# Start, quantising and last expert layer of a four-layer gated transformer: orders changed, unread products added at two waits

## The diff under test

Six edits. The context and layer 0's pack are loaded ahead of the constants, and VectorE does the weight sums and its copies of constants while it would otherwise wait. ScalarE loads its table of exponential and logarithm before its first wait. Quantising folds the factor 127 into the step that clips the maximum and leaves the other scale for after the rounding. The logits of each batch are issued as that batch's y is there, into another PSUM bank; half the token transposes come before the expert counts and half behind. Before the first expert tile TensorE does 8 products that nobody reads, and 22 more behind the last expert product; each is a 128x512 bf16 product.

```diff
-            sp.dma_start(cst[:], const).then_inc(loaded["const"], 16)
             sp.dma_start(call[:], ctxT).then_inc(loaded["ctx"], 16)
             sp.dma_start(wt["l0"][:], packs["l0"]).then_inc(loaded["l0"], 16)
+            sp.dma_start(cst[:], const).then_inc(loaded["const"], 16)
...
+            def routed3(n):
+                if n == 0:
+                    pe.wait_ge(*SCALAR["l3f scores", 3])
+                pe.wait_ge(*VECTOR["l3g aff", n])
+                for i in range(4 * n, 4 * n + 4):
+                    mm = pe.matmul(PSB[0][:, E3 * i:E3 * i + E3], y_of(n)[:, 128 * (i % 4):128 * (i % 4) + 128], w["Wg"],
+                                   start=True, stop=True)
+                if n == 3:
+                    mm.then_inc(*TENSOR.did("moe logits"))
...
                 project(i)
                 if i < 2:
                     score(i + 2)
+                else:
+                    routed3(i - 2)
             centred2(3)
+            routed3(2)
             meaned2(3)
-            for n in range(B):
-                pe.wait_ge(*VECTOR["l3g aff", n])
-            for i in range(16):
-                mm = pe.matmul(PSB[7][:, E3 * i:E3 * i + E3], y_of(i // 4)[:, 128 * (i % 4):128 * (i % 4) + 128], w["Wg"],
-                               start=True, stop=True)
-            mm.then_inc(*TENSOR.did("moe logits"))
-            for n in range(B):
+            routed3(3)
+            def token_rows(n):
                 for i in range(4):
-                    mm = pe.transpose(PSB[n][:, 128 * i:128 * i + 128], y_of(n)[:, 128 * i:128 * i + 128], ident)
+                    mm = pe.transpose(PSB[n or 4][:, 128 * i:128 * i + 128], y_of(n)[:, 128 * i:128 * i + 128], ident)
                 mm.then_inc(*TENSOR.did("moe tokens", n))
             pe.transpose(PSB[5][0:E3, 0:128], w["b2"], ident).then_inc(*TENSOR.did("moe b2"))
+            token_rows(0)
+            token_rows(1)
             pe.wait_ge(*VECTOR["moe hot"])
...
+            token_rows(2)
+            token_rows(3)
             pe.wait_ge(loaded["w2"], 16)
...
+            pe.wait_ge(scattered, 16 * 16)
+            unread(PSB[7], 8)
             turn_group(0)
...
                     down(k - 2)
+            unread(PSB[2], 22)
...
+            exp_set()
             act.wait_ge(loaded["const"], 16)
...
-                chain(v.tensor_scalar(am, am, EPS, None, ALU.max))
+                chain(v.tensor_scalar(am, am, EPS, 1.0 / 127.0, ALU.max, ALU.mult))
                 chain(v.reciprocal(inv, am))
-                v.tensor_scalar(inv, inv, 127.0, None, ALU.mult).then_inc(*VECTOR.did())
-                v.tensor_scalar(am, am, mw, 1.0 / 127.0, ALU.mult, ALU.mult).then_inc(*VECTOR.did())
...
+                v.tensor_scalar(am, am, mw, None, ALU.mult).then_inc(*VECTOR.did("l0f scale", at, u))
...
-            v.wait_ge(loaded["const"], 16)
-            v.tensor_copy(identb[:], K["ident"])
             v.wait_ge(loaded["l0"], 16)
             for a, w in enumerate((W["l0"]["w1T"], W["l0"]["w2T"])):
                 v.tensor_reduce(wabs[:, a:a + 1], w, AX.X, ALU.add, apply_absolute_value=True)\
                     .then_inc(*VECTOR.did("wabs", a))
+            v.wait_ge(loaded["const"], 16)
+            v.tensor_copy(identb[:], K["ident"])
+            v.tensor_copy(minus[:], K["minus"])
+            chain(v.memset(spare[:, 512:768], 0.0))
+            v.tensor_copy(beyond[:], K["past"])
+            v.tensor_copy(beforeb[:], K["before"])
+            v.tensor_copy(onesb[:], K["ones"])
             v.wait_ge(*TENSOR["wsum", 1])
...
-            v.tensor_copy(minus[:], K["minus"])
-            chain(v.memset(spare[:, 512:768], 0.0))
-            v.tensor_copy(beyond[:], K["past"])
-            v.tensor_copy(beforeb[:], K["before"])
-            v.tensor_copy(onesb[:], K["ones"])
```

More of the change, by code:

```diff
@@ L1975, in _ @@
                 A(flat[:, 2048 + ROW * 4 * n:2048 + ROW * (4 * n + whole)].rearrange("p (t r) -> p t r", r=ROW)[:, :, 0:128],
-                  PSB[n][:, 0:128 * whole].rearrange("p (t r) -> p t r", r=128), ACT.Identity)\
+                  PSB[n or 4][:, 0:128 * whole].rearrange("p (t r) -> p t r", r=128), ACT.Identity)\
                     .then_inc(*SCALAR.did("moe tokens", n))
@@ L2302, in quantise @@
                 chain(v.tensor_reduce(am, src, AX.X, ALU.max, apply_absolute_value=True))
-                chain(v.tensor_scalar(am, am, EPS, None, ALU.max))
+                chain(v.tensor_scalar(am, am, EPS, 1.0 / 127.0, ALU.max, ALU.mult))
                 chain(v.reciprocal(inv, am))
-                v.tensor_scalar(inv, inv, 127.0, None, ALU.mult).then_inc(*VECTOR.did())
-                v.tensor_scalar(am, am, mw, 1.0 / 127.0, ALU.mult, ALU.mult).then_inc(*VECTOR.did())
                 VECTOR.table["l0f inverse", at, u] = VECTOR.n
[L2308 to L2313, removed]
+                if not (at == 60 and u == 0):
+                    for i in range(4):
+                        last = v.tensor_scalar(src[:, i, :], src[:, i, :], inv[:, i:i + 1], MAGIC, ALU.mult, ALU.add)
+                    last.then_inc(*VECTOR.did("l0f rounded", at, u))
+                v.tensor_scalar(am, am, mw, None, ALU.mult).then_inc(*VECTOR.did("l0f scale", at, u))
                 if u:
@@ L2717, in _ @@
             v.wait_ge(*TENSOR["moe logits"])
-            chain(v.tensor_copy(table(0), PSB[7][:, 0:128]))
+            chain(v.tensor_copy(table(0), PSB[0][:, 0:128]))
             chain(v.tensor_reduce(best, lg, AX.X, ALU.max))
```

## What the kernel has to compute

```python
# each layer: x = x + tanh(g) * cross_attention(layernorm(x), ctx);  x = x + tanh(g) * ffn(layernorm(x))
# layer 0 ffn, a linear layer with quantised activations and weights
def act_quant(x):
    scale = 127.0 / jnp.clip(jnp.max(jnp.abs(x), axis=-1, keepdims=True), EPS, None)
    return jnp.clip(jnp.round(x * scale), -128.0, 127.0), scale
def qlinear(x, w, b):
    xq, sx = act_quant(x)
    wq, sw = weight_quant(w)
    return jnp.einsum('bsd,hd->bsh', xq, wq) / (sx * sw) + b
...
# layer 3 ffn
y = _layer_norm(x + _mha(x, Wqkv, bqkv, Wo, bo), g1, be1)
# _moe(y): logits = y @ Wg.T; idx = argmax(logits)
#          out[token] = relu(y @ W1[idx] + b1[idx]) @ W2[idx] + b2[idx]
z = _layer_norm(y + _moe(y, Wg, W1, b1, W2, b2), g2, be2)
```

## Where the time went without the edit

| what | value |
|---|---|
| median of three runs (each: 1722.56, 1711.97, 1721.43) | 1721.43 us |
| profiled execution, its own time | 1725.82 us |
| its span | 1724.0 us |
| TensorE busy | 1498.8 us, 87% |
| VectorE busy | 869.3 us, 50% |
| ScalarE busy | 744.3 us, 43% |
| mean granted TensorE clock | 0.934 |
| chain that ended last, by engine | PE 79%, DVE 10%, ACT 7% |
| five VectorE copies and two clears behind the context norm, before the first turn | 19.78 to 20.77 us |
| first row maximum of quantising ends; first rounding starts | 89.26 us; 90.04 us |
| last matmul of the attention's projection ends; norm's centring starts | 1586.76 us; 1587.59 us |
| scatter done; first expert tiles there | 1631.3 us; 1635.08 us |
| last expert product ends; answers back in token order | 1694.5 us; 1702.16 us |

### One profiled run, no edit

The page is one execution under the profiler, slowest core; times in us unless marked ns, Lnnn a source line. Parts: engine busy times, 40 slices in busy tenths (PEclk is TensorE's granted clock), DMA queues, the critical chain, the costliest instruction groups (busy, mean ns, idle before and its releaser), DMA issues.

```text
span 1724.0 us, 21952 instructions
## 1 busy us (share of the span) xinstructions
PE 1498.8 (87%) x8790; PEld 670.3 (39%) x8790; DVE 869.3 (50%) x1674; ACT 744.3 (43%) x1313; POOL 148.7 (9%) x209
## 2 busy tenths in 40 slices
PE   5849999998999989988579999888999889888296
PEld 2223323342444436623133333423444357333294
DVE  4475776453566452334645874524664542455212
ACT  2554556423454225343544556243454253342043
POOL 0000111100012000000000112000021000020331
PEclk9968999998999889998789999999999999989598
DMA  5000000000000100000000000000000000030341
GB/s 202 1 1 0 1 2 1 0 1 1 0 1 1 50 1 0 1 1 2 1 1 1 1 1 1 0 1 1 1 2 18 33 1 1 1 85 1 91 134 62
DMA packets 18105, 30.27 MB, mean 18 GB/s; under 512 B 4640, under 2 KB 12640, under 8 KB 17104
## 3 DMA queue, kind: packets, MB, share of 16 engines
q1 hardware_dynamic: 16752, 26.23, 4.8%
q0 software_dynamic: 1248, 2.59, 0.4%
HBM read 23.62 MB, written 5.19 MB: 17 GB/s over the span
## 4 chain that ended last, share of the span: by engine, by line
PE 79%; DVE 10%; ACT 7%; issue 2%; DMA 1%; POOL 1%; SPq 0%; POOLq 0%; DVEq 0%; ACTq 0%
PE ps L837 7%; PE ps L944 5%; PE ps L711 4%; PE ps L883 4%; PE ps L1423 3%; PE ps L1409 3%; PE ps L750 3%; PE ps L651 3%; PE ps L1077 3%; PE ps L1085 2%; PE ps L997 2%; PE ps L896 2%; PE ps L975 2%; PE ps L688 2%; PE ps L684 2%
## 5 line engine op out<-in xcount | busy, mean ns | idle before, releaser
L2115 DVE TENSOR_REDUCE peak<-ps 128x1 f32<-128x512 f32 x256 | 163.2, 682 | 90.5 <-PE ps L837 90.5
L1726 ACT ACTIVATE big<-ps 128x512 f32<-128x512 f32 x256 | 138.5, 596 | 112.9 <-PE ps L875 112.2
L837 PE MATMUL ps<-pp,qT 32*128 32x512 f32 x512 | 147.7, 661 | 1.4 <-ACT pp L1849 1.4
L866 PE MATMUL ps<-qT,pp 32*128 32x512 f32 x512 | 148.1, 654 | 0.0
L1749 ACT ACTIVATE big<-ps 128x512 f32<-128x512 f32 (+3 forms) x256 | 101.1, 436 | 101.5 <-PE ps L975 100.5
L2160 DVE TENSOR_REDUCE crest<-ps 128x2 f32<-128x512 f32 (+3 forms) x128 | 105.4, 824 | 56.3 <-PE ps L950 56.0
L975 PE MATMUL ps<-qT,pp 32*128 32x128 f32 (+3 forms) x512 | 123.1, 479 | 0.0
L1665 ACT ACTIVATE big<-ps 77x1024 f32<-77x1024 f32 x96 | 93.1, 1016 | 67.7 <-PE ps L711 67.7
L2056 DVE TENSOR_REDUCE small<-ps 128x8 f32<-128x616 f32 x96 | 76.8, 800 | 80.7 <-PE ps L684 46.4
L944 PE MATMUL ps<-pp,qT 32*128 32x384 f32 (+3 forms) x512 | 105.3, 480 | 3.5 <-DVE crest L2160 1.5
L1645 ACT ACTIVATE sq<-ps 128x512 f32<-128x512 f32 x48 | 28.7, 597 | 171.7 <-PE ps L651 171.7
(11 more groups left out here) (492 smaller groups left out, 2646.7 us busy)
## 6 DMA issues: line engine op xcount, KB each, us to landing
big<-in_w SPq DMA_DIRECT2D x23, 256.0 KB, 3.3
pt<-in_l2w SPq DMA_DIRECT2D x2, 2048.0 KB, 7.7
w_l<-in_l SPq DMA_DIRECT2D x1, 3086.0 KB, 17.7
pp<-in_w SPq DMA_DIRECT2D x1, 2048.0 KB, 9.5
big<-by_expert SPq DMA_DIRECT2D x23, 66.0 KB, 2.0
by_expert<-cst SPq DMA_DIRECT2D x1, 1472.0 KB, 16.5
cst<-in_const SPq DMA_DIRECT2D x1, 1427.5 KB, 6.5
w_l<-in_l SPq DMA_DIRECT2D x1, 1218.0 KB, 8.7
```

The costliest lines, as they stand in the source:

```text
L837: pe.matmul(rbank(x), qT[at, u, k, 128 * i:128 * i + 128], keyT(u, k)[at, :], start=True, stop=True, tile_position=(32 * c, 0)).then_inc(* ...
L866: pe.matmul(a1_bank(y), keyT(u, k)[at, 128 * j:128 * j + 128], qT[at, u, k, :], start=True, stop=False, tile_position=(32 * c, 0))
L1726: A(prob(m)[:, TURN_OF[g], :], a1_bank(tplace(m, g)), ACT.Exp).then_inc(*SCALAR.did("a1", "exp", m, g))
L2115: v.tensor_reduce(peak[:, p // 4 % 2, i, c:c + 1], rbank(ring(p, c)), AX.X, ALU.max)\
```

## Timing with the edit

The edit saved 1.0% of the run time.

| | before | after |
|---|---|---|
| median of four runs each | 1721.99 us | 1701.37 us |
| lowest to highest | 1711.97 to 1725.65 us | 1698.71 to 1704.17 us |
| profiled span | 1724.0 us | 1697.0 us |
| mean granted TensorE clock of the profiled execution | 0.934 | 0.950 |

The difference is 20.6 us by the medians. The ratio, estimated from all runs and not the quotient of the two medians, is 0.9899, with a 95% interval of 0.9855 to 0.9943. In a later comparison (7 runs after, 13 before) the medians were 1701.24 and 1718.63 us, the ratio 0.9898 with an interval of 0.9861 to 0.9935.

What follows compares the result with a forecast made beforehand. Every stage touched was taken as a serial stretch, so what leaves its chain leaves the time. 4.2 + 1.2 + 6.0 + 1.8 + 2.3 = 15.5 us, from 1721.4 to about 1706 us, range 1699 to 1713 us.

Steps and rivals of the forecast that it cites:

- The prologue: Start before the first turn: two table loads of 1.28 us, weight sums 0.75 us, copies 0.95 us; together 4.2 us.
- Quantising: Gap of 0.78 us between maximum and rounding keeps two of four small steps: 0.3 us at two places per turn, 1.2 us.
- The routing: Logits and counts behind the attention: logits end 4.7 us earlier, counts stop waiting 1.3 us for transposes; together 6.0 us.
- The last batch's eight logits: Behind the last batch, eight of 32 logit instructions remain, taking 0.9 to 1.6 us instead of 6.57 us.
- the early batches: Three early batches of logits mostly fit into waits and push the attention back by 0.5 us.
- The 8 unread products: Before the first expert tile: they fill 3.7 us of load, full clock comes 3.7 us sooner, half returns: 1.8 us.
- The 22 unread products: After the last expert product: at 0.21 us each they fill 4.7 of 7.6 us of waiting, gaining 2.3 us.
- should hold it: Last norm: the 22 products should hold the clock, 0.50 before when the answers came; 2.3 us.
- The loop's clock: Loop of 1500 us keeps its work, bar quantising; its unsteady clock widens the range more than any term.
- The strongest way to a slower kernel: Clock falls in some 50 us of the loop's matmuls, costing 25 us, ending at 1731 us; slower by over 1% 0.03.

## Afterwards

### Why the prediction was right, and where a term was not

**Main cause.** The kernel is faster because work and waits left serial stretches outside the long loop: 14.6 us by the traces, the forecast being 15.5 us. The largest part is the routing of the last layer, 5.6 us: after the attention's norm, GpSimd's first scatter starts after 12.34 us instead of 17.92. With the batched logits and split transposes alone the kernel took 1708.4 against 1715.4 us by the medians, an estimated ratio of 0.9969 (0.9936 to 1.0002), and 5.6 us of 1721 are a ratio of 0.9967. All 11 runs after average 1701.1 us and all 52 before 1716.7 us, 15.6 us apart with a standard error of 1.5, which agrees with the 14.6 us of the stages.

The forecast of 1706 us was 4.6 us above the measured 1701.4, inside the range of 1699 to 1713. The terms don't explain these 4.6 us, since they add up to 0.9 us less than forecast: the forecast set out from 1721.4 us, the median of three runs, and that is 4.7 us above the average of the 52. The chances were less good: a gain over 1% got 0.40 and one within 1% got 0.57, and it came out at 1.01%, on the border.

**The prologue, forecast 4.2 us, measured 4.26 us in the trace.** The three loads together land at 10.6 us in either order; what counts is which work waits for the last. With the weight sums done first TensorE starts 0.75 us sooner, as forecast. The two table loads of 1.28 us each and the four copies and a clear, put at 0.95 us, came out at 1.35, 1.29 and 0.87 us, so the sum is right to the hundredth (4.26 us before it was rounded down) and its later terms to 0.1 us. With the prologue put back and all else kept the kernel took 1705.9 us by the median of 7 runs, and 1701.2 us with it: 4.65 us, though with that few runs the times alone don't tell it from none. With the prologue alone, 12 runs showed no gain at all (1716.8 against 1715.4 us), at a mean clock of 0.9391 against 0.9423. Why their clock was lower stays open. The Trainium skill, "ScalarE: Activation LUTs", section "What ACT_TABLE_LOAD costs", gives about 1283 ns for the load and a drain of about 1380 ns with each switch. The trace agrees on the load (1.28 us) and shows no drain on this chain: one table load started 0.02 us behind the logarithm, and the exponential began 0.01 us after the load ended. What was gained goes by the trace.

**Quantising, forecast 1.2 us, measured 1.0 us.** The gap between maximum and rounding went from 0.78 to 0.44 us, but the scale that was moved behind the rounding still costs VectorE 0.14 us.

**The routing, forecast 6.0 us net, measured 5.6 us less 0.2 us.** Two forecasts were too high and one too low. The last batch's eight logits were put at 0.9 to 1.6 us and took 1.88, at a granted clock of 0.60; logits so gave 4.7 us where 5.2 had been counted. Once the counts no longer waited for the transposes they began 1.5 us sooner after VectorE's choice, against 1.3 forecast, but their result was copied 1.71 us after their start instead of 1.00: 0.7 us that the sum had at nothing. And the early batches cost the attention less than the 0.5 us allowed: from the end of the first batch's output projection to the last exponential of the norm it took 32.86 us with them and 32.69 without, since at full clock a batch of logits takes 0.95 us and mostly fits into VectorE's and ScalarE's steps.

**The 8 unread products, forecast 1.8 us, measured 2.6 us.** The forecast let full clock come as many microseconds sooner as there was waiting to fill, 3.7 us. It came 4.9 us sooner (1.6 us after the first tile instead of 6.5): the unread products began 3.4 us ahead of the tile, and full clock was there 5.0 us after TensorE began its work instead of 6.5. Half of 4.9 us is about what was gained. Some of the 2.6 us is the pair of executions: over four with these products and four without, the stage averaged 61.2 and 63.4 us, 2.2 us apart, and the wait from the last scatter to the first tile had been 0.3 to 0.5 us longer in the execution of before than in the other three without them. The runs don't show why the 6.5 us became 5.0; the unread products have none of the gaps that the copy behind the first tile leaves. The mechanism was right and the size too small.

**The 22 unread products, forecast 2.3 us, measured 1.2 us.** The step that failed is "should hold it": the clock was still at full when the answers came, and fell about 1 us later, so the first centring took 2.07 us as before; what is left came from the first transposes (0.66 instead of 1.11 us) and from full clock coming back earlier (0.93 over the last 16 us, 0.86 over the last 14 us before). The forecast had also misread the wait, as 7.6 us of which 4.7 would be filled: it was 5.8 us, the products left 1.0 us of it, and the clock fell even so. The number of products alone does not decide it. In all four profiled executions without them the clock was at half when the answers came; in all four with them it was at full. In two of these it then fell, and in the other two, one with only the unread products added and one with all but the prologue, it held through the first centring, and the stretch behind the last activation lost 2.7 and 2.6 us. So the 2.3 us is about what holding gives. Whether products over the whole wait would hold it each time wasn't tried.

**The loop's clock, not in the sum.** The forecast had the loop keep its work, which is right, and treated the clock as width of the range. Measured, the two profiled executions differ by 12.4 us in the loop and the last attention, 8 of them between 585 and 660 us, where the granted clock was 0.82 before and 0.95 after. A kernel with nothing added but the unread products behind the loop had 0.95 there too, all seven other profiled executions had 0.93 to 0.95, and the kernel before itself ran from 1704.8 us (mean clock 0.951) to 1728.8 us (0.932) in 48 executions. So that stretch is a difference between executions and not the change's. The Trainium skill, "TensorE: Matmul & The Clock Gate", section "What's actually happening", says that the change of clock depends on where the kernel's start falls in a count that runs on by itself, and so differs between runs of one kernel; these executions agree with a difference between runs, and don't show its origin. The four runs of before in the first comparison had a median of 1722.0 us, later ones 1715.4 and 1718.6. That is why 14.6 us of stages read as 20.6 us there and as 17.4 us in the second comparison.

**The strongest way to a slower kernel**, a clock that falls in 50 us of the loop because of the change, didn't come. That the 11 runs after had a mean clock of 0.9485 and the 48 before 0.9419 doesn't show it by itself, for 0.0056 of the difference is the 19 us less at half clock behind the attention (58 and 39 us in the two traces). Without these, the mean clocks leave 141 us at half clock in the rest of the kernel before and 136 us after, an estimate from the averages: the loop lost nothing.

### What to carry to other kernels

Where a long kernel's body is full, look at its serial ends: the load that is waited for last, table loads behind the first result, a reduction that waits for the last of several batches, products issued ahead of one that another engine awaits. Read each such gain from stage to stage in the trace, for the medians of a kernel whose time varies by 1.4% between executions can't show 1 us, and 12 runs didn't show 4. When mean clocks are compared, first take out what the change itself does to them. The 8 unread products before a known wait's end were worth about half the half-clock time that they removed; the 22 behind a burst, with 1 us of idle time still to come, kept the clock at full until the answers came in four executions of four, and through the next product in two.

### What was not expected of the hardware

- The same instructions of the two turns ran with granted clocks of 0.82 and 0.95 in one 75 us stretch, and the kernel before spread over 24 us in 48 runs; 1.24 us of time went with each 0.001 of mean clock.
- Taking 4.0 us from the start gave a ratio of 1.0000 over 12 runs (mean clock 0.9391 against 0.9423), and 4.65 us by the medians of 7 runs each when it was tried inside the whole change. Whether the lower clock was chance isn't shown.
- 22 products of 0.21 us (21 of them took 4.70 us in the trace) followed by about 1 us of waiting left the clock free to fall in two executions and to hold in two others.
